# A transposed layer input built from one product, and the second batch's work moved behind the first shift, after a serial scan

## The chip, the cores and the metric

The program runs on one core of a Trainium2 chip. The metric is the device time of one execution in microseconds (us), of which a few runs are taken and the median is given.

## What is computed

Four transformer blocks follow one another on a small batch (B = 2, T = 256 tokens, D = 128, contexts of 512 tokens). What matters here is the end of the second block and the start of the third:

```python
# second block (L1), behind its cross attention; residual has shape (B, T, 128)
U = (layernorm(x) @ W_in.T + b_in) @ Bmat              # (B, 256, 64)
def step(s, u_t):
    s = silu(s @ A.T) + u_t
    return (s, s)
_, states = scan(step, zeros((B, 64)), U.transpose(1, 0, 2))
x = residual + einsum('tbs,sh->bth', states, Cmat) + mod[:, None, :]
# third block (L2): self attention with x as query, keys, values and residual
q, k, v = heads(x @ wq + bq), heads(x @ wk + bk), heads(x @ wv + bv)   # 16 heads of 8
a = softmax(q @ k.T / sqrt(256)) * triu(ones)          # the mask behind the softmax
x = layernorm(x + merge(a @ v))                        # merge is a plain reshape
```

Then a cross attention to the context, a feed-forward part, and the fourth block (cross attention, output).

## The kernel before

Six attention layers times two batches make twelve units: units 0 and 1 are the first self attention, 2 to 5 cross attentions, 6 and 7 the third block's self attention (layer SA2), 8 and 9 its cross attention (CA2), 10 and 11 the last one (CA3). A unit is worked in groups of four heads; units 6 and 7 are groups 20 to 23 and 24 to 27, and group 28 is the first of unit 8. For every group, `scores` tiles are multiplied on PE and their row maxima taken on DVE (line 1259); `shift` turns the maxima over on PE and brings them as two rows into the packed query. For most groups a DMA of the SP queue does that (line 784), for the first group of some units, unit 6 among them, a copy on ACT does (line 1103). Then come, per 128 keys, a `step` (scores again, transposed, line 872, and exp on ACT, line 1092) and `values` (lines 898, 901, 905 in SA2, 909 elsewhere), with a triangle product on POOL in SA2; `drain` and `finish` bring the group's output to `attn` (line 1281).

Query and keys are f32 values split into three bf16 parts (`qsplit`, `ksplit`) and packed by six DMAs each, one per product term (`qload`, line 732; `kload`, line 771). In units 6 to 9 the attention's output goes through DRAM: `zstore` (line 791) writes it, `zload` (line 797) reads it back in the reshaped order, `zadd` (line 1299) adds the residual X, and then come statistics, a power on POOL, `norm`, a transpose `nT` and the next unit's `qproj`.

The order is not written by hand. `needs()` lists what each item waits for, `parts()` holds an estimated length per engine, and `schedule()` picks items one by one; each engine then executes its part of every item in that one order, and so does the SP queue. Results of PE pass through a ring of three PSUM banks in the same order.

Around the scan: `warm` items (line 917, `keep_clock`) are dummy products on PE that fill its waits. `scan` is one product `at` x UT (line 924), then for t = 1 to 255 a SiLU on ACT (line 1205) and a 64x2 product (line 929), with one dummy product in every step. Behind it, before the change: DVE adds UT to all states (line 1439), `ssm` (lines 1051 and 1052) multiplies states by Cmat and adds the `mod` row, DVE adds that to X (line 1303), `xT` transposes X on PE (line 819) and ACT copies it (line 1120); only then come `kproj`, `qproj` (line 988) and `vproj` (lines 813 and 999) of units 6 and 7, all of both batches, and the context work of unit 10 (`cT`, `kproj`, `vproj`), before the first scores.

## Time and profile before

| | us |
|---|---|
| median of 3 runs | 629.3 (627.31 to 633.41) |
| the profiled execution | 627.04, of which its span is 625.2 |
| PE busy | 531.3 (85%) |
| DVE busy | 307.8 (49%) |
| ACT busy | 266.2 (43%) |
| scan | about 245.6 to 379.8 of the span |

A timeline row gives start and length in us, engine, line, operation, output and inputs, and in brackets the idle time before it with what ended it. PE is a product on TensorE, SPq the issuing of a DMA by the SP queue. Busy PE includes the dummy products. The granted clock (PEclk) is the share of TensorE's full 2.4 GHz that was given: 1.00, or 0.50 for 1.2 GHz; a stretch with both shows a mean.

### The profile page before, as it was taken

The numbers are of one execution on the slowest core, as the hardware profiler recorded it, in microseconds if no ns is written. First come the engines' busy times: TensorE is split into PE (matmuls) and PEld (weight loads), VectorE is DVE, ScalarE is ACT, GpSimd is POOL, SyncE is SP. The second block draws the span as 40 slices with busy tenths as digits, with TensorE's granted clock in tenths as the row PEclk, the third lists the DMA queues.
The fourth block names the chain that finished last, engine by engine and source line by source line (L and its number), as shares of the span: only waits on it lengthen the run. The fifth ranks groups of instructions, "written<-read, shape, count | busy, mean of one in ns | idle before, by whom it ended". The sixth has DMA issues, their size and how long they took to land.

```text
span 625.2 us, 10254 instructions
## 1 busy us (share of the span) xinstructions
PE 531.3 (85%) x3840; PEld 278.2 (44%) x3856; DVE 307.8 (49%) x810; ACT 266.2 (43%) x578; POOL 123.9 (20%) x123
## 2 busy tenths in 40 slices
PE   4899888999898777999999999759878899499884
PEld 3565543346355333555555556425424334144332
DVE  4746489966376522000000001736567894587772
ACT  1246546564634362333333331335605557046553
POOL 9314501011110108800000000125721001010000
PEclk9999999999968798999999997769969999679997
DMA  5711310000220200000000000320141010200000
GB/s 139 305 49 41 80 53 25 2 3 2 77 51 8 69 2 1 1 1 0 1 2 0 1 1 3 95 59 3 18 84 21 17 19 2 42 2 22 6 10 10
DMA packets 41482, 20.77 MB, mean 33 GB/s; under 512 B 19464, under 2 KB 40521, under 8 KB 41290
## 3 DMA queue, kind: packets, MB, share of 16 engines
q1 hardware_dynamic: 38560, 15.43, 10.2%
q10 hardware_dynamic: 2872, 4.68, 2.1%
q8 instruction: 31, 0.51, 0.3%
q14 instruction: 19, 0.16, 0.1%
HBM read 6.54 MB, written 0.79 MB: 12 GB/s over the span
## 4 chain that ended last, share of the span: by engine, by line
PE 53%; DVE 22%; issue 7%; DMA 7%; ACT 5%; SPq 4%; POOL 1%; DVEq 0%; ACTq 0%; POOLq 0%
PE st_ps L917 13%; DVE rowmax L1259 13%; PE st_ps L929 9%; PE st_ps L872 7%; PE ring L836 5%; PE o_ps L909 5%; SPq L732 3%; DMA q_pack<-qp 2%; PE ring L813 2%; ACT probs_e L1092 2%; PE ring L988 2%; DMA q_pack<-shift_t 2%; PE ring L999 1%; PE ring L819 1%; DMA z_scratch<-attn 1%
## 5 line engine op out<-in xcount | busy, mean ns | idle before, releaser
L1259 DVE TENSOR_REDUCE rowmax<-ring 128x1 f32<-128x512 f32 (+1 forms) x288 | 183.5, 684 | 39.5 <-PE ring L836 29.6
L1092 ACT ACTIVATE probs_e<-st_ps 128x1024 f32<-128x1024 f32 x144 | 144.8, 1024 | 96.2 <-PE st_ps L872 80.2
L917 PE MATMUL st_ps<-dist_sb,idb_sb 128*128 128x512 bf16 x252 | 97.7, 394 | 0.1
L836 PE MATMUL ring<-k_odd,q_pack 96*128 96x256 bf16 (+1 forms) x224 | 67.2, 360 | 23.4 <-DMA q_pack<-qp 6.5
L1205 ACT ACTIVATE w_sb<-st_ps 64x2 f32<-64x2 f32 x255 | 42.2, 165 | 92.1 <-PE st_ps L929 92.1
L929 PEld LDWEIGHTS st_ps<-w_sb 64*64 64x64 f32 x508 | 47.7, 131 | 59.2 <-ACT w_sb L1205 59.2
L929 PE MATMUL st_ps<-w_sb 64*64 64x2 f32 x508 | 69.4, 204 | 4.2 <-ACT w_sb L1205 4.2
L1439 DVE TENSOR_TENSOR w_sb<-w_sb 64x512 f32<-64x512 f32 x1 | 0.7, 684 | 135.4 <-ACT w_sb L1205 135.4
L1478 POOL TENSOR_TENSOR rs<-ve,half 128x2 f32<-128x2 f32 x20 | 14.1, 706 | 261.8 <-DVE ve L1330 196.9
L872 PE MATMUL st_ps<-q_pack,k_odd 128*128 128x256 bf16 x320 | 56.9, 294 | 7.7 <-DMA q_pack<-shift_t 5.4
L836 PE MATMUL ring<-k_even,q_pack 96*128 96x512 bf16 x128 | 48.3, 407 | 6.8 <-DMA q_pack<-qp 3.7
L836 PEld LDWEIGHTS ring<-k_odd,q_pack 96*128 96x128 bf16 x224 | 21.1, 103 | 55.1 <-DVE rowmax L1259 22.6
L872 PEld LDWEIGHTS st_ps<-q_pack,k_odd 128*128 128x128 bf16 x320 | 30.4, 104 | 30.8 <-issue 9.6
L1495 POOL TENSOR_TENSOR kf<-kf,kp 128x512 f32<-128x512 f32 x8 | 9.3, 1159 | 175.0 <-ACT kf L1140 174.7
L909 PE MATMUL o_ps<-probs_e,v_even 128*16 128x256 f32 x512 | 39.4, 384 | 0.3
L872 PE MATMUL st_ps<-q_pack,k_even 128*128 128x256 bf16 x256 | 39.0, 278 | 0.3 <-ACT probs_e L1092 0.2
L1278 DVE RECIPROCAL rden<-ring 128x8 f32<-128x8 f32 x44 | 9.0, 204 | 60.2 <-PE ring L948 60.1
L872 PEld LDWEIGHTS st_ps<-q_pack,k_even 128*128 128x128 bf16 x256 | 22.4, 99 | 19.2 <-issue 10.4
L909 PE MATMUL o_ps<-probs_e,v_odd 128*16 128x256 f32 (+1 forms) x384 | 28.9, 385 | 0.6
L917 PEld LDWEIGHTS st_ps<-dist_sb,idb_sb 128*128 128x128 bf16 x268 | 25.9, 97 | 5.8 <-issue 0.9
L1103 ACT ACTIVATE q_pack<-ring 2x1024 bf16<-2x1024 bf16 x8 | 8.1, 1012 | 43.3 <-PE ring L849 43.3
L836 PEld LDWEIGHTS ring<-k_even,q_pack 96*128 96x128 bf16 x128 | 11.7, 98 | 31.7 <-DVE rowmax L1259 17.7
(186 smaller groups left out, 636.1 us busy)
## 6 DMA issues: line engine op xcount, KB each, us to landing
q_pack<-qp SPq DMA_DIRECT2D x72, 64.0 KB, 2.0
k_even<-kp SPq DMA_DIRECT2D x24, 128.0 KB
k_odd<-kp SPq DMA_DIRECT2D x24, 128.0 KB, 2.4
w_sb<-in_w ACTq DMA_DIRECT2D x1, 2048.0 KB
k_odd<-kp SPq DMA_DIRECT2D x18, 64.0 KB
tok_sb<-in_toks ACTq DMA_DIRECT2D x1, 832.0 KB, 7.7
q_pack<-shift_t SPq DMA_DIRECT2D x36, 4.0 KB
ctxT_sb<-in_ctx_t SPq DMA_DIRECT2D x1, 512.0 KB, 5.8
```

What stands on the lines that cost most here:

```text
L732: sp.dma_start(q_term(u, n)[:, 0:HEADS[layer] * T].rearrange("p (h t) -> p h t", t=T), qp[b][:, Q_TERM[n], :]).then_inc(q_landed[u], 16)
L813: pe.matmul(dst[:, i * 128:(i + 1) * 128], ones_row[:, :], row_sb[:, ROW[name], :], start=(i == 0), stop=False, skip_group_check=True)
L836: last = nc.tensor.matmul(to, q_rows(u, 0, rows_n)[:, h * T + qt * 128:h * T + (qt + 1) * 128], k_rows(u, 0, rows_n)[:, h * n_keys:(h + 1) ...
L872: last = nc.tensor.matmul(to, k_rows(u, 0, rows_n)[:, h * n_keys + kt * 128:h * n_keys + (kt + 1) * 128], q_rows(u, 0, rows_n)[:, h * T:(h ...
L909: last = nc.tensor.matmul(o_ps[32 * j:32 * j + wide, 0:T], v[:, kt, heads_of(gi)[j], :], e[:, j * T:(j + 1) * T], start=(kt == 0), stop=(k ...
L917: nc.tensor.matmul(st_ps[1][:, 0:512], idb_sb[:, :], dist_sb[:, :, :].rearrange("p t k -> p (t k)"), start=True, stop=True)
L929: nc.tensor.matmul(scan_ps[:, (t - 1) * B:t * B], W("at", S_STATE), G[:, t - 1, :], start=False, stop=(t == T - 1), skip_group_check=True) ...
L988: nc.tensor.matmul(dst[:, 0:src.shape[1]], W(f"{kind[0]}{layer}"), src, start=True, stop=True).then_inc(full(item), 1)
L1092: nc.scalar.activation(probs_e[n % 3][:, :], st_ps[n % 2][:, :], ACT.Exp, scale=exp_scale(STEPS[n][0])).then_inc(exp_done, 1)
L1205: nc.scalar.activation(G[:, t, :], scan_ps[:, (t - 1) * B:t * B], ACT.Silu).then_inc(scan_g, 1)
L1259: nc.vector.tensor_reduce(rowmax[gi % 2][:, qt, j0:j0 + n], src[:, :].rearrange("p (h k) -> p h k", h=n), AX_X, ALU.max)\
L1478: nc.gpsimd.tensor_tensor(rs[b][:, :], ve[b][:, :], half[:, 0:QT], ALU.pow).then_inc(chain_s[b], 1)
```

## The change

- The state without its input is kept in G, and Cmat is applied to UT and G apart. `pre` forms `mod` + UT x Cmat and adds it to X, `preT` transposes that X into XT. For batch 0 both stand before the scan, amid group 19's scores, for batch 1 behind it. `xT` becomes one product Cmat x G (already transposed) that DVE adds to XT; `ssm`, the token form, comes later, as X is next read by `zadd`. The addition of UT to all states is gone.
- Batch 1's `pre`, `preT`, `xT`, `qproj`, `kproj`, `vproj`, batch 0's `vproj` and `ssm`, and unit 10's context work come behind the first scores of unit 6.
- Units 6 and 7 have their own buffers for key parts (`kp_self`). Unit 6's six key DMAs are issued by ACT, part by part; unit 7's by SP, part by part.
- 14 in place of 8 dummy products in the first `warm`, and 10 new ones (`FIRST_BURST`) between the scan's first product and its second. ACT runs one SiLU at the first `warm` and one Exp right behind the scan, on a spare column, so that the function tables are loaded there.
- With that the planner orders the rest anew.

```diff
...
-WARM_UP = (8, 3, 2, 1)
+WARM_UP = (14, 3, 2, 1)
+FIRST_BURST = 10
...
     line([("scan",)], ("uproj", 4), ("uproj", 5), ("finish", last_group(5)), ("mod2",), ("vproj", 9), ("kload", 9))
+    line([("cnorm", 10)], ("shift", GROUP_AT[(6, 0)]))
     for b in range(B):
-        line([("ssm", b), ("xT", b), ("qproj", 2 * SA2 + b), ("qsplit", 2 * SA2 + b), ("qload", 2 * SA2 + b)], ("scan",))
-    line([("cnorm", 10)], ("scan",))
+        line([("pre", b), ("preT", b), ("xT", b)], ("uproj", 4 + b), ("mod2",))
+        line([("xT", b), ("qproj", 2 * SA2 + b), ("qsplit", 2 * SA2 + b), ("qload", 2 * SA2 + b)], ("scan",))
+        line([("ssm", b)], ("xT", b), ("shift", GROUP_AT[(6, 0)]))
+        line([("zadd", 2 * SA2 + b)], ("ssm", b))
+    line([("scan",)], ("preT", 0))
+    line([("pre", 1)], ("scan",), ("shift", GROUP_AT[(6, 0)]))
+    line([("vproj", 6)], ("scores", GROUP_AT[(6, 0)], 3))
+    for kind in ("qproj", "kproj", "vproj"):
+        line([(kind, 7)], ("shift", GROUP_AT[(6, 0)]))
...
+        def key_parts(u):
+            return kp_self[UNITS[u][1]] if UNITS[u][0] == SA2 else kp[KSPLITS.index(u) % 2]
+
         def landings(u):
 
             return 16 * (TERMS + (u in ONES_AT) + (UNITS[u][0] == CA3))
 
         def keys_free(e, i):
 
-            if i >= 2:
+            if i >= 2 and UNITS[KSPLITS[i]][0] != SA2:
...
+
+                    sp.wait_ge(late_cleared, 2)
+                    for part in range(PARTS):
+                        if part < 2:
+                            sp.wait_ge(k_parts[1], 2 + part + 1)
+                        else:
+                            sp.wait_ge(keys_split, KSPLITS.index(7) + 1)
+                        for n in range(TERMS):
+                            if K_TERM[n] == part:
+                                sp.dma_start(k_term(7, n).rearrange("p (h t) -> p h t", t=T), key_parts(7)[:, part, :]).then_inc(k_landed[7], 16)
...
                                  start=True, stop=False, skip_group_check=True).then_inc(scan_pre, 1)
+                keep_clock(FIRST_BURST)
...
                 elif kind == "xT":
-                    taken(pe, ("ssm", item[1]))
-                    turn(item, X[item[1]])
+                    b = item[1]
+                    if b == 0:
+                        pe.wait_ge(first_state, 1)
+                        pe.wait_ge(scan_g, T - 1)
+                    dst = claim(pe, item)
+                    nc.tensor.matmul(dst[:, 0:T], W("cmat", S_STATE), G[:, :, b], start=True, stop=True).then_inc(full(item), 1)
...
-                elif kind == "ssm":
+                elif kind == "pre":
                     b = item[1]
-                    pe.wait_ge(states_done, 1)
+                    taken(pe, ("mod2",))
+                    taken(pe, ("uproj", 2 * CA1 + b))
                     dst = claim(pe, item)
                     for qt in range(QT):
                         to = dst[:, qt * 128:(qt + 1) * 128]
                         nc.tensor.matmul(to, ones_row[:, :], modrow[:, b, :], start=True, stop=False)
-                        last = nc.tensor.matmul(to, G[:, qt * 128:(qt + 1) * 128, b], W("cmat", S_STATE), start=False, stop=True)
+                        last = nc.tensor.matmul(to, UT[:, qt * 128:(qt + 1) * 128, b], W("cmat", S_STATE), start=False, stop=True)
+                    last.then_inc(full(item), 1)
+                elif kind == "preT":
+                    taken(pe, ("pre", item[1]))
+                    turn(item, X[item[1]])
+                elif kind == "ssm":
+                    b = item[1]
+                    dst = claim(pe, item)
+                    for qt in range(QT):
+                        last = nc.tensor.matmul(dst[:, qt * 128:(qt + 1) * 128], G[:, qt * 128:(qt + 1) * 128, b], W("cmat", S_STATE), start=True, stop=True)
                     last.then_inc(full(item), 1)
...
-                elif kind == "xT":
-                    src = filled(act, item)
-                    nc.scalar.activation(XT[item[1]][:, :], src[:, 0:T], ACT.Copy).then_inc(free(item), 1)
...
                         act.wait_ge(keys_split, i)
-                    if layer == SA0:
-                        nc.scalar.activation(kp[i % 2][:, 0, 0:n], src[:, 0:n], ACT.Identity, bias=C("bk0")).then_inc(k_parts[UNITS[u][1]], 1)
-                    elif layer != SA2:
+                    if layer in (SA0, SA2):
+                        nc.scalar.activation(key_parts(u)[:, 0, 0:n], src[:, 0:n], ACT.Identity, bias=C(f"bk{layer}")).then_inc(k_parts[UNITS[u][1]], 1)
+                    else:
...
+                elif item == ("kload", 6):
+
+                    act.wait_ge(late_cleared, 2)
+                    for part in range(PARTS):
+                        if part < 2:
+                            act.wait_ge(k_parts[0], 2 + part + 1)
+                        else:
+                            act.wait_ge(keys_split, KSPLITS.index(6) + 1)
+                        for n in range(TERMS):
+                            if K_TERM[n] == part:
+                                act.dma_start(k_term(6, n).rearrange("p (h t) -> p h t", t=T), key_parts(6)[:, part, :]).then_inc(k_landed[6], 16)
...
+                elif item == ("warm", 0):
+                    nc.scalar.activation(spare[:, :], col_sb[:, 0:1], ACT.Silu)
...
+                    nc.scalar.activation(spare[:, :], col_sb[:, 0:1], ACT.Exp)
...
                     residual(u)
+                    if UNITS[u][0] == SA2:
+                        taken(dve, ("ssm", b))
...
+                elif kind == "preT":
+                    src = filled(dve, item)
+                    nc.vector.tensor_copy(XT[item[1]][:, :], src[:, 0:T]).then_inc(free(item), 1)
+                elif kind == "xT":
+                    src = filled(dve, item)
+                    taken(dve, ("preT", item[1]))
+                    nc.vector.tensor_tensor(XT[item[1]][:, :], src[:, 0:T], XT[item[1]][:, :], ALU.add).then_inc(free(item), 1)
...
-                    p = kp[i % 2]
+                    p = key_parts(u)
                     taken(dve, ("kproj", u))
-                    if UNITS[u][0] == SA2:
-                        keys_free(dve, i)
-                        own(nc.vector.tensor_copy(p[:, 0, 0:n], kf[:, 0:n]))
-                        after_own()
...
-                    own(nc.vector.memset(G[:, 0, :], 0.0))
-                    after_own()
-                    dve.wait_ge(scan_g, T - 1)
-                    nc.vector.tensor_tensor(G[:, :, :], G[:, :, :], UT[:, :, :], ALU.add).then_inc(states_done, 1)
+                    nc.vector.memset(G[:, 0, :], 0.0).then_inc(first_state, 1)
```

What PE does behind the scan, before the change (the first two rows are the scan's last step; line 836 is `scores`, 872 a step):

```order
L929 MATMUL st_ps<-w_sb 64x2
L917 MATMUL st_ps<-dist_sb,idb_sb 128x512
...
L819 MATMUL ring<-id_sb,X 128x128 x4
L988 MATMUL ring<-XT,w_sb 128x256
L813 MATMUL ring<-row_sb,ones_row 128x128 x2
L999 MATMUL ring<-w_sb,XT 128x128 x2
L813 MATMUL ring<-row_sb,ones_row 128x128 x2
L999 MATMUL ring<-w_sb,XT 128x128 x2
L988 MATMUL ring<-XT,w_sb 128x256 x3
L976 MATMUL ring<-id_sb,cn 128x128 x4
L999 MATMUL ring<-w_sb,cT 128x128 x4
L988 MATMUL ring<-cT,w_sb 128x512
L836 MATMUL ring<-k_odd,q_pack 128x256 x12
```

And after it (line 1000 is the new `xT`, 1017 a projection, 837 and 1028 `vproj`, 1091 `ssm`, 1081 and 1082 `pre`, 860 `scores`, 896 a step):

```order
L1000 MATMUL ring<-w_sb 128x256
L1017 MATMUL ring<-XT,w_sb 128x256 x2
L860 MATMUL ring<-k_odd,q_pack 128x256 x12
L873 MATMUL ring<-idb_sb,shift_p 2x128 x8
L837 MATMUL ring<-row_sb,ones_row 128x128 x2
L1028 MATMUL ring<-w_sb,XT 128x128 x2
L860 MATMUL ring<-k_odd,q_pack 128x256 x2
L1091 MATMUL ring<-w_sb 128x128 x2
L1081 MATMUL ring<-modrow,ones_row 128x128
L1082 MATMUL ring<-w_sb 128x128
...
L896 MATMUL st_ps<-q_pack,k_odd 128x256 x8
```

Three products stand ahead of the scores where 33 products and transposes stood; a value projection, `ssm` and batch 1's `pre` now stand between the first shift and the first step.

The SP queue from unit 6's store to unit 7's, before (791 `zstore`, 797 `zload`, 784 a shift, 732 `qload` of unit 8, 771 and 777 keys):

```order
56 L791 DMA z_scratch6<-attn0 128x16x8 x2
57 L784 DMA q_pack1<-shift_t2 2x4x256
58 L797 DMA z0<-z_scratch6 128x2x128
59 L732 DMA q_pack0<-qp0 8x16x256 x6
60 L771 DMA k_odd1<-kp1 8x16x512 x6
61 L777 DMA k_odd1<-w_sb 1x16x512
62 L791 DMA z_scratch7<-attn1 128x16x8 x2
63 L797 DMA z1<-z_scratch7 128x2x128
```

And after (815 `zstore`, 821 `zload`, 808 a shift, 795, 799 and 801 keys, 747 `qload` of unit 8):

```order
52 L815 DMA z_scratch6<-attn0 128x16x8 x2
53 L808 DMA q_pack1<-shift_t2 2x4x256
54 L795 DMA k_odd0<-kp0 8x16x512 x6
55 L799 DMA k_odd0<-in_ones 2x8192
56 L801 DMA k_odd0<-w_sb 1x16x512
57 L821 DMA z0<-z_scratch6 128x2x128
58 L795 DMA k_odd1<-kp1 8x16x512 x6
59 L801 DMA k_odd1<-w_sb 1x16x512
60 L815 DMA z_scratch7<-attn1 128x16x8 x2
61 L747 DMA q_pack0<-qp0 8x16x256 x6
62 L821 DMA z1<-z_scratch7 128x2x128
```

Unit 10's eight key DMAs now stand ahead of unit 6's `zload`, and unit 7's `zstore` ahead of unit 8's `qload`.

## Rows read from the trace of the kernel before

**Rows 1.** First line of the page: span and instructions

```profile
span 625.2 us, 10254 instructions
```

**Rows 2.** Timeline (start us, us, engine, line, operation, what ended its idle time), before group 19's shift

```profile
220.32 3.14 DVE L1259 TENSOR_REDUCE rowmax<-ring 128x1 f32<-128x512 f32 x5 [1.63 <-PE ring L836]
...
226.70 1.05 PE L872 MATMUL st_ps<-q_pack,k_odd 128*128 128x256 bf16 x8 [0.36 <-DMA q_pack<-shift_t]
```

**Rows 3.** Timeline, from the last norm before the scan to its first steps

```profile
237.60 1.97 DVE L1340 TENSOR_SCALAR nrm<-X,mv,rs 128x128 f32<-128x128 f32 x2 [0.88 <-POOL rs L1478]
...
239.62 0.65 PE L819 MATMUL ring<-id_sb,nrm 128*128 128x128 f32 x2 [2.58 <-DVE nrm L1340]
...
244.27 1.28 ACT L1205 ACT_TABLE_LOAD   x1
...
244.35 1.04 PE L924 MATMUL st_ps<-w_sb 64*64 64x512 f32 x2 [0.20 <-issue]
...
245.78 0.27 PE L929 MATMUL st_ps<-w_sb 64*64 64x2 f32 x2 [0.39 <-ACT w_sb L1205]
```

**Rows 4.** Timeline, from the scan's end to the first scores behind it

```profile
379.89 0.68 DVE L1439 TENSOR_TENSOR w_sb<-w_sb 64x512 f32<-64x512 f32 x1 [135.45 <-ACT w_sb L1205]
...
380.63 0.48 PE L1051 MATMUL ring<-modrow,ones_row 1*128 1x128 f32 x2 [0.72 <-DVE w_sb L1439]
...
382.42 0.42 DVE L1303 TENSOR_TENSOR X<-ring,X 128x256 f32<-128x256 f32 x1 [1.85 <-PE ring L1052]
...
386.94 1.22 PE L813 MATMUL ring<-row_sb,ones_row 1*128 1x128 f32 x4
...
391.40 2.40 PE L988 MATMUL ring<-XT,w_sb 128*128 128x256 f32 x6
...
397.09 0.42 SPq L736 DMA_DIRECT2D q_pack<-in_ones  x1
...
398.97 0.83 PE L836 MATMUL ring<-k_odd,q_pack 96*128 96x256 bf16 x6 [1.92 <-DMA q_pack<-in_ones]
```

**Rows 5.** Busy time by stretch: length, PE, PEld, DVE, ACT, POOL, PEclk, DMA share, GB/s

```profile
384.00:399.00 15.00, 12.30 (x45) 8.55 (x46) 7.04 (x19) 4.73 (x10) 0.00 (x0) 0.69 0.21 55
...
399.00:406.00 7.00, 5.64 (x30) 2.81 (x31) 5.62 (x11) 2.93 (x4) 2.31 (x2) 0.58 0.35 95
```

**Rows 6.** Timeline of the first attention groups behind the scan

```profile
403.40 6.58 SPq L771 DMA_DIRECT2D k_odd<-kp  x10
...
415.79 1.03 PE L872 MATMUL st_ps<-q_pack,k_odd 128*128 128x256 bf16 x4 [4.83 <-DMA q_pack<-shift_t]
...
422.21 1.02 ACT L1092 ACTIVATE probs_e<-st_ps 128x1024 f32<-128x1024 f32 x1
...
425.12 0.62 PE L898 MATMUL o_ps<-probs_e,den_sb 128*16 128x256 f32 x8
...
426.12 0.61 PE L872 MATMUL st_ps<-q_pack,k_odd 128*128 128x256 bf16 x4
```

**Rows 7.** Timeline, from the last shift of units 6 and 7 into unit 8

```profile
443.23 0.63 SPq L784 DMA_DIRECT2D q_pack<-shift_t  x1
...
443.90 0.40 SPq L797 DMA_DIRECT2D z<-z_scratch  x1
...
459.08 0.29 DVE L1281 TENSOR_TENSOR attn<-ring,rden 128x32 f32<-128x32 f32 x2
...
461.33 5.39 PE L836 MATMUL ring<-k_even,q_pack 96*128 96x512 bf16 x10 [2.53 <-DMA q_pack<-qp]
...
473.11 0.43 DVE L1299 TENSOR_TENSOR r<-z,X 128x256 f32<-128x256 f32 x1 [2.27 <-DMA z<-z_scratch]
```

**Rows 8.** Timeline, from unit 9's last group into unit 10

```profile
533.38 1.30 SPq L791 DMA_DIRECT2D z_scratch<-attn  x2
...
535.14 3.99 SPq L732 DMA_DIRECT2D q_pack<-qp  x6
...
541.10 3.19 PE L836 MATMUL ring<-k_odd,q_pack 96*128 96x512 bf16 x6 [6.55 <-DMA q_pack<-qp]
```

More of the change, by code:

```diff
@@ L201, in parts @@
         "kproj": [("PE", 0.5 * wide), ("ACT", 0.4 * wide if wide == 1 else 1.2)], "ksplit": [("DVE", 1.5) if kind == "ksplit" and layer_of(item) in (SA0, SA2) else ("POOL", 1.3)], "krest": [("POOL", 1.3), ("ACT", 0.7)],
-        "kload": [("ACT" if item == ("kload", 0) else "SP", 3.9), ("DMA", 2.2)],
+        "kload": [("ACT" if item in (("kload", 0), ("kload", 6)) else "SP", 3.9), ("DMA", 2.2)],
         "vproj": [("PE", 0.6 * wide), ("ACT", 0.4 * wide)],
@@ L205, in parts @@
         "relu": [("PE", 0.5), ("ACT", 0.5)], "win": [("PE", 0.5), ("ACT", 0.5)], "uproj": [("PE", 0.5), ("ACT", 0.5)],
-        "ssm": [("PE", 0.7), ("DVE", 0.5)], "xT": [("PE", 0.3), ("ACT", 0.5)],
+        "ssm": [("PE", 0.7), ("DVE", 0.5)], "xT": [("PE", 0.5), ("DVE", 0.5)], "pre": [("PE", 1.0), ("DVE", 0.5)], "preT": [("PE", 0.4), ("DVE", 0.5)],
         "ctxstats": [("DVE", 2.8), ("POOL", 3.5)], "cnorm": [("POOL", 4.0)], "cT": [("PE", 0.5), ("ACT", 0.7)],
@@ L329 @@
 IN_RING = {"scores", "shift", "finish", "attnT", "oproj", "nT", "qproj", "kproj", "vproj", "glu", "ffout", "relu",
-           "win", "uproj", "ssm", "xT", "cT", "mod1", "mod2", "flag"}
+           "win", "uproj", "ssm", "xT", "cT", "mod1", "mod2", "flag", "pre", "preT"}
 FIRST = {"inputs": 3.0, "step": 0.03, "values": -0.6, "shift": 1.24, "finish": 0.5, "drain": 0.5, "triangle": -0.6, "scores": 0.0}
@@ L537, in build_program @@
         G = w_sb[0:S_STATE, 1536:1536 + T * B].rearrange("p (t b) -> p t b", b=B)
+        kp_self = [w_sb[:, at:at + PARTS * T // 2].bitcast(BF16).rearrange("p (n t) -> p n t", n=PARTS) for at in (W_COLS["q1"][0], W_COLS["w3"][0])]
+        spare = sb("spare", [128, 1])
         ring = [stack.enter_context(nc.psum_tensor(f"ring{k}", [128, 512], F32)) for k in range(RING)]
@@ L748, in _ @@
                                 sp.dma_start(k_term(1, n).rearrange("p (h t) -> p h t", t=T), kp[KSPLITS.index(1) % 2][:, part, 0:T]).then_inc(k_landed[1], 16)
-                elif kind == "kload" and item != ("kload", 0):
+                elif kind == "kload" and item not in (("kload", 0), ("kload", 6)):
                     u = item[1]
@@ L1297, in _ @@
                     residual(u)
+                    if UNITS[u][0] == SA2:
+                        taken(dve, ("ssm", b))
                     dve.wait_ge(z_landed[u], 16)
                     nc.vector.tensor_tensor(r[b][:, :, :], z[b][:, :, :], X[b][:, :, :], ALU.add).then_inc(chain_s[b], 1)
-                elif kind == "ssm":
+                elif kind in ("pre", "ssm"):
                     b = item[1]
```

11 lines of the change are left out of this document (5 added, 6 removed).

## The prediction

> **What bounds the kernel now.** I read the page first: the profiled execution took 627.04 us, of which 625.2 is its span [rows 1]. Then the timeline, followed through the chain of waits, in three places: into the scan, out of it, and from one attention unit to the next. The scan itself is a strict alternation of PE and ACT from 245.78 to about 379.8 [rows 3, 4], and none of its 254 steps is changed. What can move is the path into it, where PE waits 2.58 us for DVE's norm [rows 3], and the path out of it: from the scan's end, about 379.8, to the first scores at 398.97 are 19.2 us, a serial run over DVE, PE, ACT and SP that ends with a DMA's landing [rows 4]. Behind that PE stands still once more, 4.83 us, for a shift queued behind key loads on SP [rows 6]. Unit 8 then starts at 461.33, again right behind a landing [rows 7].
>
> I write S for the scan's end (379.8 before) and count from there. Each term says how much later (+) or earlier (−) the kernel is than before.
>
> **Ahead of the scan.** `pre` and `preT` of batch 0 now stand amid group 19's scores. DVE takes five row maxima in a run there, 3.14 us, and the next step waits for the DMA of the shift that they lead to [rows 2]: what DVE loses here goes straight to the scan. `pre` costs PE 1.79 us (380.63, first product of `ssm`, to 382.42, where DVE takes batch 0's sum [rows 4]), while DVE has only about a tile's worth of work in hand, 0.6. That leaves 1.2, plus two DVE operations of 0.42 [rows 4] on DVE's own line: **+2.0** (bounds: 0.8 if PE's part hides, 2.6 if none does).
>
> **Into the scan.** The table load (1.28, at 244.27) ran beside the product of line 924 (1.04, from 244.35), so taking it away frees about 0.1: the first SiLU now waits for that product. By the Trainium skill, "ScalarE: Activation LUTs", section "What ACT_TABLE_LOAD costs", a switch is about 2.66 us with its drain; that would give back 2.7 in place of 0.1. The trace does not bear it out here: SiLU, product and all are under way at 245.78, 0.23 behind the load's end [rows 3]. The ten new dummy products stand in PE's order ahead of t = 2. One of 512 columns takes 0.213 us at 2.4 GHz and 0.427 at 1.2 GHz (columns over clock), so ten cost 2.1 at the high level, of which the first SiLU covered 0.2: +1.9. Against that, 14 dummies instead of 8 fill half of PE's 2.58 us before `nT`; if the clock then stays up, `nT`, `win` and `uproj` run at full speed, which I put at −1.1 (the transposes at 239.62 took 0.65 [rows 3]; a third of that and of each of the two projections is what I count, and part of two short dummy runs). Sum with the 0.1: **+0.9**, at worst +3.6 (clock low all through, dummies at 0.427).
>
> **Out of the scan.** The path is: one product of 256 columns (three took 2.40 at the low clock, so 0.8 each, 0.4 plus a latency of about 0.4 at the high one [rows 4]), DVE's addition 0.42, the key and query products, DVE's first query part, at about S+3.1. The SP queue issues one load in 0.66 (ten took 6.58 [rows 6]); six are 3.9, with 0.6 of waiting for the second part, which now stands behind `ksplit` on DVE; the mask row's landing comes 1.88 behind its issue (397.09 to 398.97 [rows 4]). Together 3.1 + 3.9 + 0.6 + 1.9 = 9.5: first scores at S+9.5 instead of S+19.2. The key loads, on ACT, end sooner. "DMA: Bandwidth & Descriptors", section "Issuing engines are not separate DMA queues" (the Trainium skill), says that both queues run on the same 16 engines, so only issuing time is saved; by it nothing changes here as long as the engines have room, and their share was 0.21 [rows 5]. ACT's table load for Exp lies beside PE and DVE work. **−9.7**, between −8.5 and −10.3.
>
> **What that start costs.** Most of it was no saving of work but work pushed behind the scores, and there it is on PE's path. PE stood idle for 7 us before its scores, so I take the clock as low (0.58 in the stretch of rows 5 that held the same scores). From first scores to the exp of step 68 the kernel before took 23.2 us (398.97 to 422.21 [rows 4, 6]). Of that the 4.83 for the shift [rows 6] goes: SP has only unit 6's loads ahead of it. Added on PE, in order: `vproj` 2.4 (two times 1.22 for bias and product), `ssm` 1.4, batch 1's `pre` 2.9, `preT` 0.5, `xT` 0.9, all at the low clock (the `ssm` row and that of line 813 in [rows 4], the former doubled as it ran at full speed); then `qproj` and `kproj` 0.9, `ssm` 0.9, `vproj` 1.3 at the high one; `cT` 0.6; and the two value steps and a finish that now precede step 68, 2.0 (one value step is 1.00, 425.12 to 426.12 [rows 6]). That is 13.8. PE had other idle time, 1.4 of the 7 us in [rows 5] and as much again behind it, of which the new work fills 2.3. So 23.2 − 4.8 + 13.8 − 2.3 = 29.9, against 23.2: **+6.7**. Shift 22 sits behind unit 7's thirteen loads on SP, but is ready only as they end; it is late next. The order up to the last shift of unit 7 (443.23 [rows 7]) also differs: two value steps and a finish are done, another value step, a step (together 1.4) come later, unit 10's key and value products (1.9) come in: about **−1.5**.
>
> **From unit 6 to unit 8.** Here the order speaks against the change. `zload` of unit 6 was issued 0.67 behind the last shift (443.90). Now eight key DMAs stand ahead, 5.0 us of issue. The chain `zadd`, norm, `nT` stands in PE's order, so PE waits for it, ahead of the last value step; PE's other work hides some 3 of the 5: **+1.8** on the end of unit 7 (bounds 0 and 5.0). Then `qload` of unit 8. Before, it was long issued when unit 7's last group was done (459.37, the end of its two products) and scores began 1.96 later, at 461.33 [rows 7]. Now it is queued behind unit 7's `zstore`, which waits for that very group. The trace has this very order once: `zstore` at 533.38, `qload` at 535.14 for 3.99, scores at 541.10, that is 7.7 [rows 8]. There the query parts were ready late by 0.4; I take 7.4, so **+5.4**. In return `zload` of unit 7 goes out sooner, and DVE does not stand for it (2.27 at 473.11 [rows 7]); one longer DVE line before the shift eats a little: **−2.0**.
>
> **The sum.** 2.0 + 0.9 − 9.7 + 6.7 − 1.5 + 1.8 + 5.4 − 2.0 = +3.6. Against its own 627.04 that is 630.6. The median of before, 629.3, lies 2.3 above that execution; I give 631.0, a little above the sum for that. About 1% (6.3 us) is what a measurement of this kernel can tell from no change, so 623.0 and 635.6 are the marks against the median.
>
> **Rivals.**
> - *PE stays at 1.2 GHz.* The 7 us of idle PE and the one-row and 64-row products behind it keep the clock down through steps 66 and 67, and the burst before t = 2 runs low. For: in 384 to 399 PE was busy 12.30 of 15 us and still had 0.69 [rows 5]. Against: it was back at full speed in the end. Price: 2.9 for batch 1's products and 2.2 for the first values and steps, plus 2.7 at the scan's entry: 7.8 over the sum, 638. It decides if the clock is not back by S+31. Chance 0.27.
> - *The early start carries.* The clock returns as soon as the scores run, which halves `vproj`, `ssm` and `pre` (−3.7), DVE's slack hides PE's part of `pre` before the scan (−1.2), and PE's work covers `zload` (−1.8): 624; with a `qload` quicker than in rows 8, 622. For: 4.83 + 1.4 us of idle there to fill. Against: rows 8. Chance 0.20, somewhat less of it below 623.
> - *The edits cancel otherwise*: gains before and losses behind are both half as large, because a common bound (DVE's maxima in unit 8) absorbs them: 627 to 629. Chance 0.08.
> - *As summed*, 626 to 635: 0.45.
>
> The range reaches from the fast rival's inside to the slow one's: 622.5 to 638.5. Faster by over 1%: 0.17. Within 1%: 0.53. Slower by over 1%: 0.30.
>
> **What would show it.** Right: scores 9 to 10 us behind the scan, scan start 2 to 4 later, the exp of step 68 some 39 behind the scan's end (42.4 before), PE with a wait of 6 us or more for `q_pack<-qp` ahead of unit 8, no DVE wait for unit 7's `z`. Wrong: granted clock at 1.00 in the first 15 us behind the scores; `zload` of unit 6 not late for PE; the scan's step, about 0.53, changed at all, which would outweigh everything here, as 0.01 in each of 254 steps is 2.5 us.

## The result and the profile after

| | before | after |
|---|---|---|
| median of 4 runs | 631.36 us (627.31 to 633.41) | 649.35 us (647.41 to 650.12) |
| ratio | | 1.030, 95% interval 1.025 to 1.035 |
| the profiled execution | 627.04, its span 625.2 | 649.3, its span 647.5 |

The change makes the kernel 3% slower. The ratios, here and below, leave out executions of 706 us and more, which experiment 8 is on. The page of after:

```profile
span 647.5 us, 10331 instructions
PE 547.5 (85%) x3884; PEld 283.7 (44%) x3884; DVE 307.7 (48%) x813; ACT 266.2 (41%) x580; POOL 123.5 (19%) x123
```

PE is busy for 85% in both. To find where the 22.3 us between the two spans arise I compare the starts of the 144 exps (ACT, `probs_e`) and of a few other rows. Of the 22.3, 1.8 are there by step 40 already (a stretch at 1.2 GHz at 132 us, ahead of all that is edited). I put them down to the chance of one execution: the profiles of experiments 1, 3 and 4 don't have them. The places that the prediction counts follow.

Timeline of after, from the first warm to the scan's second product (answers to [rows 3]; start, length, engine, line, operation, idle time and what ended it):

```profile
239.11 4.14 PE L941 MATMUL st_ps<-dist_sb,idb_sb 128*128 128x512 bf16 x14
...
241.59 1.97 DVE L1392 TENSOR_SCALAR nrm<-X,mv,rs 128x128 f32<-128x128 f32 x2 [0.88 <-POOL rs L1530]
...
243.62 0.44 PE L843 MATMUL ring<-id_sb,nrm 128*128 128x128 f32 x2 [0.37 <-DVE nrm L1392]
...
248.12 2.33 PE L941 MATMUL st_ps<-dist_sb,idb_sb 128*128 128x512 bf16 x10
...
250.38 0.27 PE L954 MATMUL st_ps<-w_sb 64*64 64x2 f32 x2
```

t = 2 is at 250.38, 4.6 later than before: 1.8 by chance, 1.5 for `pre` and `preT` (together the 3.3 by which the exps 60 to 63 are late), and 1.3 in the entry, 0.7 of it ahead of the norm and 0.6 behind. The 14 dummies fill PE's wait, the transpose runs at full speed (0.44 instead of 0.65), and the ten in front of t = 2 take 2.33. The scan itself adds 0.2.

Out of the scan (answers to [rows 4]); its last SiLU ends at 384.58, which is S:

```profile
384.59 1.28 ACT L1255 ACT_TABLE_LOAD   x1
384.68 0.69 PE L1000 MATMUL ring<-w_sb 64*128 64x256 f32 x2
385.40 0.42 DVE L1442 TENSOR_TENSOR XT<-ring,XT 128x256 f32<-128x256 f32 x1 [138.16 <-PE ring L1000]
385.88 1.13 PE L1017 MATMUL ring<-XT,w_sb 128*128 128x256 f32 x4 [0.52 <-DVE XT L1442]
...
387.71 4.18 SPq L747 DMA_DIRECT2D q_pack<-qp  x6
...
391.94 0.61 SPq L751 DMA_DIRECT2D q_pack<-in_ones  x1
395.02 3.20 PE L860 MATMUL ring<-k_odd,q_pack 96*128 96x256 bf16 x12 [8.01 <-DMA q_pack<-in_ones]
...
410.01 1.94 ACT L1131 ACTIVATE probs_e<-st_ps 128x1024 f32<-128x1024 f32 x2 [0.59 <-PE st_ps L896]
...
429.41 1.94 ACT L1131 ACTIVATE probs_e<-st_ps 128x1024 f32<-128x1024 f32 x2
```

First scores stand at S+10.4, 8.7 nearer to the scan than before. The second exp row is step 68: 34.4 us behind the first scores, where before it was 23.2. The busy times by stretch (columns as in [rows 5]) name the reason:

```profile
388.00:421.50 33.50, 25.22 (x103) 15.41 (x106) 16.68 (x40) 5.95 (x9) 2.54 (x2) 0.50 0.15 40
423.00:462.00 39.00, 31.30 (x411) 18.87 (x402) 18.09 (x47) 22.54 (x36) 22.72 (x21) 1.00 0.17 33
```

TensorE has 1.2 GHz for 34 us in one piece, and all of batch 1's `pre`, `xT`, projections and both value projections fall into it.

From the last shift of unit 7 into unit 8 (answers to [rows 7]):

```profile
450.15 0.63 SPq L808 DMA_DIRECT2D q_pack<-shift_t  x1
450.90 3.97 SPq L795 DMA_DIRECT2D k_odd<-kp  x6
...
456.07 0.58 SPq L821 DMA_DIRECT2D z<-z_scratch  x1
...
460.65 1.33 DVE L1351 TENSOR_TENSOR r<-z,X 128x256 f32<-128x256 f32 x1 [2.69 <-DMA z<-z_scratch]
...
465.53 0.69 PE L843 MATMUL ring<-id_sb,nrm 128*128 128x128 f32 x2 [3.24 <-DVE nrm L1392]
...
470.37 0.29 DVE L1331 TENSOR_TENSOR attn<-ring,rden 128x32 f32<-128x32 f32 x2
...
470.69 1.29 SPq L815 DMA_DIRECT2D z_scratch<-attn  x2
...
472.02 4.37 SPq L747 DMA_DIRECT2D q_pack<-qp  x6
...
478.25 4.39 PE L860 MATMUL ring<-k_even,q_pack 96*128 96x512 bf16 x8 [8.62 <-DMA q_pack<-qp]
```

`zload` is issued 5.9 us behind the last shift (0.67 before), the transpose of its norm waits, and from unit 7's last group to unit 8's scores are 7.6 us (1.96 from the end of its two products before). Inside unit 8's first steps a further stretch is new. The exps of steps 80 to 82 and of step 83 before:

```profile
470.98 2.86 ACT L1092 ACTIVATE probs_e<-st_ps 128x1024 f32<-128x1024 f32 x3 [1.55 <-PE st_ps L872]
...
474.09 1.02 ACT L1092 ACTIVATE probs_e<-st_ps 128x1024 f32<-128x1024 f32 x1 [0.25 <-PE st_ps L872]
```

And after (the first row is `zadd` of unit 7, the second has steps 80 and 81, the last is step 83):

```profile
481.89 0.42 DVE L1351 TENSOR_TENSOR r<-z,X 128x256 f32<-128x256 f32 x1
...
488.02 1.94 ACT L1131 ACTIVATE probs_e<-st_ps 128x1024 f32<-128x1024 f32 x2 [1.13 <-PE st_ps L896]
...
490.49 0.38 PE L843 MATMUL ring<-id_sb,nrm 128*128 128x128 f32 x2
...
492.22 0.70 PE L1017 MATMUL ring<-XT,w_sb 128*128 128x256 f32 x2 [1.13 <-ACT XT L1156]
...
497.40 1.02 ACT L1131 ACTIVATE probs_e<-st_ps 128x1024 f32<-128x1024 f32 x1 [1.46 <-PE st_ps L896]
```

The transpose of unit 7's norm and unit 9's query projection, and with them several score tiles of the next groups, now stand ahead of step 83, whose exp comes at 497.40, 9.4 us behind that of step 80; before these 9.4 were 3.1.

### The profile page after: what moved, and what is told of

The parts are those of the page before. It is cut to its first block, busy times and chain, and to the rows that moved or that the text cites. A ratio compares the mean times of both kernels' runs of the same rounds, so it can differ in the third digit from the quotient of the medians.

```text
span 647.5 us, 10331 instructions
## 1 busy us (share of the span) xinstructions
PE 547.5 (85%) x3884; PEld 283.7 (44%) x3884; DVE 307.7 (48%) x813; ACT 266.2 (41%) x580; POOL 123.5 (19%) x123
## 4 chain that ended last, share of the span: by engine, by line
PE 57%; DVE 21%; issue 6%; ACT 5%; DMA 5%; SPq 4%; POOL 1%; DVEq 0%; POOLq 0%; ACTq 0%
PE st_ps L941 13%; DVE rowmax L1309 12%; PE st_ps L954 8%; PE st_ps L896 7%; PE o_ps L933 6%; PE ring L860 6%; SPq L747 3%; DMA q_pack<-qp 3%; ACT probs_e L1131 2%; PE ring L1017 2%; PE ring L837 2%; PE ring L1028 1%; PE ring L973 1%; PE ring L873 1%; ACT o_sb L1137 1%
## 5 line engine op out<-in xcount | busy, mean ns | idle before, releaser
L941 PE MATMUL st_ps<-dist_sb,idb_sb 128*128 128x512 bf16 x284 | 107.2, 392 | 0.0
L860 PE MATMUL ring<-k_odd,q_pack 96*128 96x256 bf16 (+1 forms) x224 | 68.8, 369 | 27.6 <-DMA q_pack<-in_ones 8.0
L860 PE MATMUL ring<-k_even,q_pack 96*128 96x512 bf16 x128 | 49.6, 420 | 14.0 <-DMA q_pack<-qp 9.8
L1563 POOL TENSOR_TENSOR probs_m<-probs_e,tri_sb 128x512 f32<-128x512 f32 x16 | 20.3, 1270 | 166.2 <-ACT probs_e L1131 148.3
L933 PE MATMUL o_ps<-probs_e,v_even 128*16 128x256 f32 x512 | 40.9, 394 | 0.3
L896 PE MATMUL st_ps<-q_pack,k_even 128*128 128x256 bf16 x256 | 40.5, 284 | 0.2 <-ACT q_pack L1142 0.2
L941 PEld LDWEIGHTS st_ps<-dist_sb,idb_sb 128*128 128x128 bf16 x284 | 27.4, 97 | 8.5 <-issue 2.5
```

The source lines that it names most:

```text
L860: last = nc.tensor.matmul(to, q_rows(u, 0, rows_n)[:, h * T + qt * 128:h * T + (qt + 1) * 128], k_rows(u, 0, rows_n)[:, h * n_keys:(h + 1) ...
L896: last = nc.tensor.matmul(to, k_rows(u, 0, rows_n)[:, h * n_keys + kt * 128:h * n_keys + (kt + 1) * 128], q_rows(u, 0, rows_n)[:, h * T:(h ...
L933: last = nc.tensor.matmul(o_ps[32 * j:32 * j + wide, 0:T], v[:, kt, heads_of(gi)[j], :], e[:, j * T:(j + 1) * T], start=(kt == 0), stop=(k ...
L941: nc.tensor.matmul(st_ps[1][:, 0:512], idb_sb[:, :], dist_sb[:, :, :].rearrange("p t k -> p (t k)"), start=True, stop=True)
L1563: nc.gpsimd.tensor_tensor(probs_m[n % 2][:, :, :], src, tri_sb[:, :].unsqueeze(1).broadcast_to([128, 4, 128]), ALU.mult).then_inc(masked, 1)
```

## The experiments

All start from the kernel after, unless said otherwise. `move(item, behind, 1)` puts an item of the list of items at another place, which moves it on every engine and queue that has a part of it. Ratios are against before, which was measured anew with each set of runs, with their 95% interval; that of after is 1.030.

**1. The entry dummies.**

```diff
-WARM_UP = (14, 3, 2, 1)
-FIRST_BURST = 10
+WARM_UP = (8, 3, 2, 1)
+FIRST_BURST = 0
```

> The dummy products at the scan's entry are put back to what they were before the change (8 instead of 14 in the first warm, none instead of 10 between the scan's first product and t = 2); all else is as after the change. Theory A (the dummies cost what the trace after shows at the entry): from the norm's end to t = 2 were 6.82 us with them and 6.21 without, so t = 2 comes 0.6 to 1.0 earlier and the whole kernel 0.6 to 1.0 faster than after, about 648.5. Rival (the dummies pay, since without them the granted clock falls at the entry and the short transposes and projections take twice as long): no gain or 1 to 2 us slower than after.

Measured: 1.028 (1.021 to 1.035), from two of four executions (648.45 and 646.34 us); its profile has t = 2 at 247.06, 4.9 us behind the norm's end, where after has 6.8. So the ten dummies cost 2.0, twice what Theory A gave, and the longer warm nothing: with 8 dummies too the transpose behind the norm took 0.44. But the other two executions took 725.8 and 731.3 us. That is followed up in experiment 8.

**2. SP's order alone.**

```diff
+move(("kload", 10), ("zload", 6), 1)
+move(("qload", 8), ("kload", 11), 0)
```

> On the SP queue alone two items change places: unit 10's key loads go behind unit 6's zload, and unit 8's query load goes ahead of unit 11's key load and of unit 7's zstore. Theory A (the order on SP costs what the trace shows at these two places): zload of unit 6 was issued 5.9 us behind the last shift instead of 0.67, and unit 8's scores came 7.6 us behind unit 7's last group instead of 2.3; undone, that gives 1.8 to 5 and 5.4 us, together 7 to 10: 639.5 to 642. The scores of unit 8 then come about 2 us behind unit 7's last group. Rival B (the loss is TensorE's clock behind the first scores, 34 us at 1.2 GHz, and PE has work to fill these waits): at most 3 us, 646.5 or more.

Measured: 656.57 us, 1.043 (1.038 to 1.048), 7 us **slower** than after. Theory A fails; the rival's "646.5 or more" takes the time in, but not for the rival's reason. Timeline of unit 8's first group:

```profile
476.87 4.39 PE L870 MATMUL ring<-k_even,q_pack 96*128 96x512 bf16 x8 [5.87 <-DMA q_pack<-qp]
...
487.00 0.36 SPq L831 DMA_DIRECT2D z<-z_scratch  x1
489.23 0.42 DVE L1361 TENSOR_TENSOR r<-z,X 128x256 f32<-128x256 f32 x1 [8.63 <-DMA z<-z_scratch]
...
490.32 1.21 PE L870 MATMUL ring<-k_even,q_pack 96*128 96x512 bf16 x2 [9.05 <-DVE rowmax L1319]
```

In DVE's order `zadd` of unit 7 stands amid the maxima of unit 8's first group. Whoever lets `qload` and the key loads go ahead of `zstore` makes DVE stand there for 8.6 us. Nor did the earlier `zload` of unit 6 (issued at 453.27) help much: its `zadd` was queued on DVE behind a finish and came at 460.34. An order is a matter of all queues together.

**3. The clock: dummies into the idle time.**

```diff
+SCHED.insert(SCHED.index(("scores", 20, 0)), ("fill", 26, 0))
```

> 26 dummy products of 512 columns are put on PE into its 8 us of idle time ahead of unit 6's first scores, nothing else changes. They need 5.5 us at 2.4 GHz and 11 at 1.2 GHz. Rival B (the idle time ahead of the scores is what brings the clock down, and the low clock through the next 34 us is the main loss): granted clock 1.00 through most of the 34 us behind the first scores, the exp of step 68 6 to 9 us earlier, and the kernel 6 to 9 us faster than after, 640 to 643. Theory A (the work and the order behind the first scores cost, whatever the clock): the exp of step 68 at most 2 to 4 us earlier, and the end at most 3 earlier, as the wait on SP's loads takes it back; or the clock falls all the same behind the scan, because of the steady 0.53 us alternation in it.

Measured: 649.55 us, 1.034 (1.027 to 1.040), no gain. The stretches of its trace:

```profile
386.00:393.50 7.50, 4.94 (x23) 2.06 (x21) 2.58 (x7) 0.00 (x0) 0.00 (x0) 1.00 0.41 108
394.00:420.50 26.50, 25.24 (x106) 15.29 (x104) 14.61 (x33) 5.95 (x9) 2.53 (x2) 0.50 0.08 22
```

The dummies hold 2.4 GHz up to the scores, and there it falls all the same, with PE then busy 25.24 of 26.50 us. The exp of step 68 is no earlier, and neither is the end of the low stretch (37 to 38 us behind the scan in both). The idle time is not what makes it; the scores and small products behind it are run at 1.2 GHz either way. The Trainium skill, "TensorE: Matmul & The Clock Gate", section "What's actually happening", has the clock follow how busy PE has been; by the busy share of the profile, 0.95 at 0.50 here, that can't be read off.

**4. Pushed work into the idle time.**

```diff
+for item in (("ssm", 0), ("pre", 1), ("preT", 1), ("vproj", 6)):
+    move(item, ("scores", 20, 0), 0)
```

> Batch 0's ssm, batch 1's pre and preT and unit 6's value projection stand ahead of unit 6's first scores instead of behind them, in PE's 8 us of idle time there; nothing else changes. They took PE 1.4 + 2.9 + 0.5 + 2.4 = 7.2 us at the low clock. Theory A (that work is what stands between the first scores and step 68, and it costs what it takes on PE): first scores at most 0.5 us later, the exp of step 68 6 to 7 us earlier, and the whole kernel 5 to 7 faster, 642.5 to 644.5, the more so as PE's clock does not see an idle stretch. Rival C (PE's path behind the scores is bound by something else, by the shift's landing or DVE's maxima, which this work only fills): the exp of step 68 less than 3 us earlier, and PE waits where the work was.

Measured: 645.75 us, 1.025 (1.019 to 1.030).

```profile
393.28 3.20 PE L870 MATMUL ring<-k_odd,q_pack 96*128 96x256 bf16 x12 [1.17 <-DMA q_pack<-in_ones]
```

In its trace the first scores wait 1.17 us instead of 8.01, and the exp of step 68, counted from step 63's, is 6.4 us earlier than in after; 5.3 of that are left at the end. The median shows 3.6, a little less than Theory A's 5 to 7. The theory holds in the main: this work costs what it takes on PE, and had a free place. TensorE's stretch at 1.2 GHz is shorter here too (389.9 to 413.8, where after has 387.9 to 421.8); what share of the 6.4 us that is, no run shows.

**5. The order behind unit 7's last shift.** Put back whole, in its first part, and in its second:

```diff
+for item, behind in (
+    (("zload", 6), ("cT", 11)),
+    (("kload", 10), ("zload", 6)),
+    (("zadd", 6), ("vproj", 11)),
...
+    (("zload", 7), ("scores", 29, 1)),
+    (("zadd", 7), ("scores", 29, 4)),
...
+    move(item, behind, 1)
```

> From the last shift of unit 7 to the end of the program every engine's order is that of the kernel before, with unit 10's key loads on SP right behind unit 6's zload; up to that shift all is as after the change. From that shift to the last exp the kernel before took 171.2 us (443.23 to 614.38) and after the change 186.6 (450.15 to 636.79). Theory A (the planner's new order of the work behind that shift, three quarters of it far from the lines that were edited, costs 15.4 us): the kernel gets 13 to 15 us faster, 634.5 to 636.5, what is left being the 6.9 us by which that shift itself is late. Rival B (TensorE's low clock behind unit 7, 27 us in after against 14 in before, comes from the state the change leaves the engines in, not from the order): it gains 5 us or less, 644 or more.

> A part of the run with the tail's order of before: only the stretch from the last shift of unit 7 to unit 8's query load is put back, on all engines (zload of unit 6 ahead of unit 10's key loads; zadd, norm, transpose and unit 8's query projection at their places of before; unit 8's query load ahead of unit 11's key loads and unit 7's zstore). Unit 7's zload and zadd, and all behind, stay as after. Theory A with the loss in unit 6's late chain: unit 8's first scores come 18 us behind the last shift as before (443.23 to 461.33), against 28.1 after (450.15 to 478.25), so 8 to 10 us faster, 639.5 to 641.5. Theory A2 (moving the query load ahead only shifts the wait to DVE, as in the run with SP's order alone, where DVE stood 8.6 us for unit 7's z amid the maxima of unit 8): unit 8's scores start early, but its first exp is no more than 3 us earlier, and the time is 646 to 653.

> The other part: unit 6's chain stays as after, but unit 8's query load stands ahead of unit 11's key loads and unit 7's zstore, and from unit 7's zload on (its zadd, norm and query projection behind the maxima of unit 8's first group and later) the order is that of before on all engines. Theory A2 predicts that DVE no longer stands for unit 7's z in front of unit 8's first maxima: against the run with SP's order alone (656.6) 9 to 12 us faster, that is 645 to 648, and against after 2 to 5 faster, since unit 8's query load still waits for a late query projection. If instead most of the loss is unit 7's early chain among unit 8's steps (steps 80 to 83 took 9.4 us where before they took 3.1), it is 640 to 644.

Measured: whole 635.97 us, 1.012 (1.007 to 1.018); first part 652.68, 1.038 (1.033 to 1.043); second part 642.89, 1.023 (1.018 to 1.029). The whole gives 13.4 us, so about two thirds of the loss is this order (by the profiles 7.7 of the 20.5 us without chance are left, by the ratios 1.2% of 3.0%). The first part alone gives nothing, in spite of scores that come 19.3 us behind the shift as Theory A wanted:

```profile
470.59 4.17 PE L885 MATMUL ring<-k_even,q_pack 96*128 96x512 bf16 x8 [2.14 <-DMA q_pack<-qp]
...
483.02 0.42 DVE L1376 TENSOR_TENSOR r<-z,X 128x256 f32<-128x256 f32 x1 [8.92 <-DMA z<-z_scratch]
```

It is Theory A2: the same wait of DVE as in experiment 2. The second part gives 6.5, inside the 640 to 644 that stood for unit 7's early chain, and only with it does the first give its 6.9. That part also moves steps and score tiles of unit 8, so it doesn't show the chain's share alone. With the whole put back:

```profile
469.08 5.37 PE L962 MATMUL ring<-k_even,q_pack 96*128 96x512 bf16 x10 [2.15 <-DMA q_pack<-qp]
...
481.91 1.02 ACT L1233 ACTIVATE probs_e<-st_ps 128x1024 f32<-128x1024 f32 x1 [0.29 <-PE st_ps L998]
```

The second row is the exp of step 83, 3.2 us behind that of step 80 (3.1 before). Steps 83 to 108 then stay 7.8 to 8.1 us behind those of before, 6.5 of it from ahead of that shift (449.75 against 443.23).

The rival of the first expectation was TensorE's clock. From that shift to 500 us after has 27 us at 1.2 GHz (462.9 to 469.7, 473.1 to 490.2 and 497.0 to 500.4), before 14, and the whole put back 14 again. So the clock comes with the order; what part of the 13.4 us is its price, no run separates.

**6. The three together** (1, 4 and the whole of 5).

> Three edits together: the order of before from the last shift of unit 7 on, batch 0's ssm, batch 1's pre and preT and unit 6's value projection in PE's idle time ahead of unit 6's first scores, and the dummy products at the scan's entry as before the change. If the terms add (13 to 15, then 3.6 to 6, then about 2): 627 to 631, level with the kernel before or just under it, so that the nearer first scores behind the scan are worth next to nothing net of batch 1's work that follows them. If the gain of the early start was only hidden by these three: 622 to 626, faster than before. If they share one cause (the clock): 634 or more.

Measured: 1.0035 (0.9999 to 1.0071), about 631 us: the terms add. Its exp of step 64 is 6.1 us *ahead* of before, that of step 68 3.2, that of step 79 only 0.3.

**7. Where the lead goes.** `g1_before_order` has the products of the change, and behind unit 6's path to its loads the order of before; `g3_unit7_ahead` is the three together, and only moves unit 7's part ahead of unit 6's scores too.

```diff
+for item, behind in (
...
+    (("xT", 1), ("vproj", 6)),
+    (("qproj", 7), ("xT", 1)),
+    (("kproj", 7), ("qproj", 7)),
...
```

> All products of the change are kept (pre, preT, the one-product xT, own key buffers, key loads on ACT, table loads), with the entry dummies of before. Behind the scan unit 6's path to its loads comes first; then, ahead of its scores, ssm, pre and preT of batch 1, both value projections, unit 7's projections and loads and unit 10's context work, as the kernel before has them; from the first scores on every engine follows the order of before. Theory A (the products are sound, it is the order that costs): PE has some 12.7 us of work behind the projections, so first scores stand at about S+15 instead of S+19.2 before; unit 7's loads are done earlier, so most of the 4.83 us of waiting for the shift goes too; against it stand 1.6 ahead of the scan. 3 to 6 us faster than before: 622 to 626. Rival (what is gained ahead of the scores was never on the path, as DVE's maxima or the shift bound what follows, or the clock falls more): 627 to 631, level with before.

> As the run with all three edits (about 630), but batch 1's xT, ssm, projections and key and query loads also stand ahead of unit 6's first scores, while unit 10's work stays among the attention steps, with the planner's order of after up to unit 7's last shift. In the run with all three edits the exp of step 64 was 6.4 us ahead of before and that of step 79 only 0.6. Theory A (batch 1's and unit 10's work on PE, pushed behind the scores, takes back what the early start gives, one to one): first scores about 5 us later, the lead at step 79 unchanged or 1 to 2 us larger, 628 to 630. Rival D (the lead is lost to the order of steps, values and shifts in units 6 and 7, whatever work stands among them): the lead at step 79 is 2 to 5 us smaller, 632 to 635.

Measured: 1.0010 (0.9987 to 1.0033) and 1.0017 (0.9984 to 1.0051); both level with before. In the first the scores are not at the S+15 that its Theory A gave but later than before, S+21.5 (404.62):

```profile
397.04 1.22 PE L986 MATMUL ring<-row_sb,ones_row 1*128 1x128 f32 x4
...
398.19 1.22 PE L1177 MATMUL ring<-w_sb,XT 128*128 128x128 f32 x4
...
401.04 2.08 PE L1177 MATMUL ring<-w_sb,cT 128*128 128x128 f32 x8 [0.78 <-ACT cT L1310]
402.91 1.92 PE L1166 MATMUL ring<-cT,w_sb 128*128 128x512 f32 x2
404.62 1.06 PE L1009 MATMUL ring<-k_odd,q_pack 96*128 96x256 bf16 x4
```

PE has no gap of a microsecond there but one of 1.8: it is the bound, at 1.2 GHz, where before the context products ran in 1.16 and 1.02. What it gives back is the wait for the shift, 1.24 instead of 4.83. In the second the lead at step 66 is 8.2 us and at step 79 0.9, 0.6 more than in the three together: Theory A. The early start is real, but PE owes the same work a little later.

**8. The ten dummies and the scan's clock.** `g4_pre_in_wait` is g1 with `pre` and `preT` in PE's wait for the norm; `h1_burst` adds the ten dummies ahead of t = 2 to that, `h2_warm14` the longer first warm; `h4_before_early_table` is the kernel before with one line:

```diff
+                elif item == ("warm", 0):
+                    nc.scalar.activation(spare[:, :], col_sb[:, 0:1], ACT.Silu)
```

> As the run in which every engine follows the order of before from the first scores on, but batch 0's pre and preT stand in PE's wait of 2.58 us for the last norm before the scan, and no longer amid the maxima of the last cross attention group, where they cost 1.5 to 1.75 us. If that wait covers them: 1.5 us faster than that run, and 4 to 8 faster than before (621 to 625). If the norm or its transpose is delayed by DVE's addition and copy, or the clock is low there: no gain, or up to 1 slower.

> As the run with pre and preT of batch 0 in PE's wait for the norm (there 10 of 13 executions took 710 to 717 us, with TensorE at 1.2 GHz all through the scan), but with the 10 dummy products between the scan's first product and t = 2; the first warm stays at 8. Theory P (these ten keep the clock up into the scan, whose step is then 0.53 us instead of 0.84): no execution above 640 us, median 632 to 634. Rival (it is the length of the first warm, or the place of pre, that decides): several executions above 700.

> The same with 14 instead of 8 dummy products in the first warm, and none between the first product and t = 2. Theory P: executions above 700 us remain, in a like share. Rival Q (PE's busy stretch from the first warm on is what counts): none above 640, median 631 to 633.

> The kernel before, with one edit: ACT runs one SiLU on a spare column at the first warm, so the function table is loaded there and not beside the scan's first product. By the trace of before, where the load took 1.28 us of which 1.04 lay beside that product, the first SiLU comes about 0.1 to 0.2 earlier: 629.5, no measurable change. If the early load is what makes the scan start at the low clock in some executions, then some of these take 705 to 715 us; if pre and preT or the new order are needed for that, none does.

Three of these profiles (all but `h1_burst`) have nearly the whole scan at 1.2 GHz. That of `g4_pre_in_wait`:

```profile
246.00:250.00 4.00, 3.74 (x16) 1.43 (x15) 0.06 (x1) 1.14 (x6) 3.88 (x2) 0.93 0.00 2
250.00:300.00 50.00, 48.13 (x176) 23.09 (x179) 0.00 (x0) 9.83 (x60) 13.97 (x11) 0.50 0.00 1
300.00:400.00 100.00, 96.72 (x352) 46.28 (x358) 0.00 (x0) 19.66 (x119) 0.00 (x0) 0.50 0.00 1
```

and its steps, 0.84 apart, with the dummy at 0.61 and the product at 0.37:

```profile
321.08 0.61 PE L1092 MATMUL st_ps<-dist_sb,idb_sb 128*128 128x512 bf16 x1
...
321.62 0.37 PE L1105 MATMUL st_ps<-w_sb 64*64 64x2 f32 x2
321.93 0.61 PE L1092 MATMUL st_ps<-dist_sb,idb_sb 128*128 128x512 bf16 x1
```

0.31 more in each of 254 steps is 79 us, which fits the times of these executions. All but the three profiled ones are counted by their time alone:

| | executions | at 706 us or more |
|---|---|---|
| early table load, no ten dummies: `e1_entry` | 4 | 2 |
| all three edits (one of 2314.7 us left out) | 9 | 3 |
| `g1_before_order` and `g3_unit7_ahead` | 20 | 3 |
| `g4_pre_in_wait` | 13 | 10 |
| `h2_warm14` (the longer warm alone) | 12 | 5 |
| `h4_before_early_table` | 13 | 1 |
| ten dummies: after, five variants of it with 4 each, and `e3_fill` | 28 | 0 |
| ten dummies: `h1_burst`, `h3_best` | 24 | 0 |
| before, in its four sets of 7, 13, 29 and 35 | 84 | 0 |

In these kernels the ten dummies decide: 10 of 13 become 0 of 12 by them alone (though on another chip), and the longer warm, measured beside `h1_burst` on the same chip, doesn't replace them (5 of 12 against 0 of 12). What makes one execution of a kernel take the low level and the next not, no run shows; before has no ten dummies and shows none in 84. `h1_burst` gave 1.0058 (1.0029 to 1.0087), the other three executions of `g4_pre_in_wait` 1.0069 (1.0010 to 1.0129), the others of `h2_warm14` 1.0006 (0.9969 to 1.0042) and of `h4_before_early_table` 0.9987 (0.9959 to 1.0015), so the early table load gains nothing that can be measured. One in 13 against none in 84 doesn't settle whether it puts the kernel before at risk.

`g4_pre_in_wait` also missed its gain: DVE's addition stood ahead of the norm, which began at 239.17 instead of 237.60.

**9. The best orders together.**

> The order with unit 7's work ahead of unit 6's first scores, and the order of before from the last shift of unit 7 on (median of undisturbed executions 632, profile 627.9), with two more edits: pre of batch 0 behind the last norm (its addition no longer ahead of the norm on DVE) and preT behind that norm's transpose, and the ten dummy products ahead of t = 2 for the clock. Terms: 1.6 gained ahead of the scan, 1.0 lost to preT on PE's path and 2.0 to the ten dummies: 629 to 633, and none above 640. If the ten dummies are covered or pre and preT are both free, 627 to 629, a version level with before; nothing here gives more than 1% under before.

Measured: 628.94 us, 0.9994 (0.9961 to 1.0027), none of 12 above 635. With `pre` behind the norm its exps 60 to 63 are level with before instead of 1.8 behind; the scan's entry takes 2.0 more with the ten dummies. The best version that I found is level with before.

## Why the prediction was wrong

The direction of the sum (+3.6) was right, its size was not: by the traces it is +20.5 without the 1.8 of chance.

| term | predicted | by the traces | |
|---|---|---|---|
| Ahead of the scan | +2.0 | +1.5 | right |
| Into the scan | +0.9 | +1.5 | right in kind: ten dummies +2.0 (experiment 1), clock behind the norm −1.3, a projection ahead of it at 1.2 GHz and the scan the rest |
| Out of the scan | −9.7 | −8.7 | right; the mask row's landing took 3.08, not 1.88 |
| What that start costs | +6.7 | +11.2 | mis-sized |
| up to the last shift | −1.5 | −0.3 | mis-sized |
| `zload` behind eight key DMAs | +1.8 | +4.4 | mis-sized |
| `qload` behind `zstore` | +5.4 | +5.6 | right as a size; its remedy isn't |
| From unit 7's `zadd` on | −2.0 | +5.3 | wrong sign |

The 0.9 into the scan has a slip in it: the 0.1 that the table load frees was added and not taken off, so its own terms give 0.7.

**"What that start costs"** took the clock as low for the first products and as back at full speed from batch 1's `qproj` on, as the clock of before had changed levels every 3 to 10 us. It was low for 34 us, to S+37. The rival "PE stays at 1.2 GHz" had named this with the mark S+31 and a price of 2.9 + 2.2 for this part; 4.5 came. Half of its reason, the idle time ahead of the scores, fell in experiment 3; the other half, the small products, no run tries apart. The work counted is about right (experiment 4: four of its items, put at 7.2 us, came to 6.4), at the low clock's durations.

**"`zload` behind eight key DMAs"**: the issue was about right (5.2 us and not 5.0), but "PE's other work hides some 3 of the 5" was not: that chain (`zadd`, norm, transpose) had also been moved back in DVE's and PE's order, and from there PE's transpose waited 3.24 us. I had read the order on SP, where the diff pointed, and not where the waiting items stood on DVE.

**"In return `zload` of unit 7 goes out sooner … −2.0"** failed in sign, and it is the largest miss, 7.3 us. The wait of DVE did go (its `zadd` at 481.89 has none). But the chain behind it, norm, transpose, `qproj` and `qsplit` of unit 9, came with it into unit 8's first steps, that is into the 9.4 us between steps 80 and 83. The prediction set nothing against the wait for that. Put late again, the chain gives 6.5 us together with the query load and the order of unit 8's steps (experiment 5), so its own share stays open. About 2 us of the 5.3 lie behind step 108, where the stretch at 1.2 GHz into unit 10 is 20.5 us long (555.0 to 575.5) and not 17.0 (536.7 to 553.7); with the whole order put back it is 17.0 and 0.6 us is left. Of the marks in "What would show it", the scan's start (4.6 later, 2.8 without chance), PE's wait ahead of unit 8 (8.62) and DVE without one were met; the scores missed theirs narrowly (10.4 and not 9 to 10), the exp of step 68 widely (S+44.8 and not 39), and there was no mark on unit 8's steps, where the largest miss lay.

Of the ranges, the upper end (638.5) came from one rival at a time. The clock (+4.5), the chain of unit 6 (+2.6) and that of unit 7 (+7.3) missed in one direction, two of them for one reason: a new order moves chains on every engine.

## What to carry to other kernels

When a scheduler makes the order anew, compare the order on every engine up to the end of the program: about two thirds of this loss lay 65 us and more behind the scan's end, far from the lines that were edited, and two items moved on one queue alone made it worse. Work pushed off a path that ends in a wait belongs into that wait, not behind it. Dummy products ahead of a long serial loop are to be judged by the worst of many executions, since here they cost 2 us each time and spare 80 in some.

## What was not expected of the hardware

- The granted clock that TensorE has some 2 us into the scan lasts, in every profile here, to the scan's end: 0.50 or 1.00, with the same instructions in each step (busy 96.72 of 100 us at 0.50). In the three profiles at 0.50 the first steps still ran at 2.4 GHz, some 2 us of them in `g4_pre_in_wait`.
- "ScalarE: Activation LUTs", section "What ACT_TABLE_LOAD costs" (the Trainium skill) has a drain behind the load. None shows here either: the load at 384.59 took 1.28, and the Exp behind it was under way at 385.89.
- The mask row's DMA landed 3.08 us behind its issue, against 1.88 before, with ACT's and SP's loads under way together (DMA share 0.41 in 386 to 393.5 of experiment 3). This agrees with the Trainium skill, "DMA: Bandwidth & Descriptors", section "Issuing engines are not separate DMA queues": two queues save issuing time and share the engines. That the sharing is the cause was not tried apart.
